# Low halves of shared blocks 5 to 8 from VectorE to GpSimd, and GpSimd's weight pieces moved to later attention sequences

### What does this kernel compute?

```python
x = x + tanh(g_xattn[0]) * xattn(layernorm(x), ctx, ctx, frac, ...)   # 16 sequences, 16 heads of 16
xf = layernorm(x).reshape(2048, 256)
top_w, top_i = top_k(xf @ gate_w + gate_b, 2)
gw = softmax(top_w)
for e in range(8):
    h = gelu(xf @ w1[e] + b1[e])                                      # 256 -> 1024
    out += combine[:, e:e+1] * (h @ w2[e] + b2[e])                    # 1024 -> 256
shared = gelu(xf @ ws1 + bs1) @ ws2 + bs2
x = x + tanh(g_ffn[0]) * (out + shared)
```

### What was edited?

GpSimd takes the low halves of blocks 1 to 8 in place of 1 to 4, with no weight pieces between them: its two last low halves of pieces (16 and 17) follow block 8. VectorE's routing is no longer interrupted by blocks 5 and 6, and it makes three payloads before its loop, which now begins at block 9. The 16 weight pieces of GpSimd beside the attention go to the sequences in `PIECE_IN` in place of one for each, and the loads of pieces follow. ScalarE waits in block 4 for piece 15 only, no longer for piece 16.

```diff
-LOWS_AT = (7, 10, 12, 14, 16, 18, 20, 21, 22, 23, 24, 26, 28, 30)
-ROWS_AT = (7, 8, 9, 10, 11, 12, 13, 14, 15, 16, 17, 18, 19, 20, 21)
+LOWS_AT = (9, 10, 12, 14, 16, 18, 20, 21, 22, 23, 24, 26, 28, 30)
+ROWS_AT = (9, 10, 11, 12, 13, 14, 15, 16, 17, 18, 19, 20, 21)
...
-POOL_SPLITS = range(1, 5)
+POOL_SPLITS = range(1, 9)
+PIECE_IN = (1, 3, 5, 6, 7, 8, 9, 9, 10, 11, 11, 12, 13, 13, 14, 15)
@@ sync, for b in range(2, B)
-                load_piece(b // 2, b % 2)
+                for m in range(2, NOW):
+                    if PIECE_IN[m - 2] + 2 == b:
+                        load_piece(m // 2, m % 2)
@@ gpsimd
             for b in range(B):
                 if b + 8 < B:
                     clip(b + 8)
-                piece(b // 2, b % 2)
+                mine = [m for m in range(NOW) if PIECE_IN[m] == b]
+                for m in mine[:1]:
+                    piece(m // 2, m % 2)
                 if b >= 2:
                     deviation2(b - 2)
                 if b + 7 < B:
                     split_difference(b + 7)
+                for m in mine[1:]:
+                    piece(m // 2, m % 2)
...
-                if m >= DEEP:
-                    piece_low(NOW // 2, m - DEEP)
+            for k in range(2):
+                piece_low(NOW // 2, k)
@@ scalar
                 if m < DEEP + 2:
-                    act.wait_ge(converted, NOW + m - DEEP)
+                    act.wait_ge(converted, NOW)
                     piece_high(NOW // 2, m - DEEP)
@@ vector
             normed_rows(1)
-            split_shared(POOL_SPLITS[-1] + 1)
             dve.wait_ge(rank_ps, 1)
...
-            split_shared(POOL_SPLITS[-1] + 2)
...
-            payload(0)
+            for b in range(3):
+                payload(b)
...
-            for m in range(POOL_SPLITS[-1] + 3, HC * GROUPS):
+            for m in range(POOL_SPLITS[-1] + 1, HC * GROUPS):
                 split_shared(m)
                 if m in ROWS_AT:
-                    payload(1 + ROWS_AT.index(m))
+                    payload(3 + ROWS_AT.index(m))
```

### Where does the old version spend its time?

The page is one execution under the profiler, slowest core; times in us unless marked ns, Lnnn a source line. Parts: engine busy times, 40 slices in busy tenths (PEclk is TensorE's granted clock), DMA queues, the critical chain, the costliest instruction groups (busy, mean ns, idle before and its releaser), DMA issues.

```text
span 473.9 us, 17350 instructions
## 1 busy us (share of the span) xinstructions
PE 452.7 (96%) x6382; PEld 385.4 (81%) x6399; DVE 356.3 (75%) x862; ACT 309.9 (65%) x860; POOL 246.2 (52%) x283
## 2 busy tenths in 40 slices
PE   7999999998999999789999999999999999999993
PEld 3566688897999977466667999999999999999993
DVE  4798788997999977889987786666566666665552
ACT  4997799998999995687886554433443344434440
POOL 4889999999556447077781022322232223222333
PEclk9999999998999999999999999999999999999998
DMA  8704446747656468126335753343223322332221
GB/s 297 273 24 96 94 129 162 223 133 215 185 154 191 138 212 321 47 80 225 121 118 117 177 153 55 46 62 50 46 44 56 55 44 44 55 46 41 31 27 18
DMA packets 58518, 54.52 MB, mean 115 GB/s; under 512 B 35616, under 2 KB 48992, under 8 KB 58336
## 3 DMA queue, kind: packets, MB, share of 16 engines
q1 hardware_dynamic: 51744, 44.79, 33.2%
q0 software_dynamic: 6720, 8.98, 10.2%
HBM read 30.94 MB, written 18.17 MB: 104 GB/s over the span
## 4 chain that ended last, share of the span: by engine, by line
PE 51%; POOL 13%; DMA 11%; ACT 10%; DVE 9%; issue 4%; SPq 1%; POOLq 0%; ACTq 0%; DVEq 0%
PE banks L1340 25%; PE bank L1340 24%; DMA out<-xrow,idu 7%; ACT W L783 4%; POOL W L640 3%; ACT W L789 2%; DMA d_dram<-W 2%; POOL W L632 1%; DMA W<-wproj 1%; POOL W L626 1%; PE bank L1447 1%; POOL W L617 1%; POOL W L616 1%; POOL W L618 1%; DVE hsplit L1115 1%
## 5 line engine op out<-in xcount | busy, mean ns | idle before, releaser
L929 ACT ACTIVATE hbuf<-banks,b1t 128x128 f32<-128x128 f32 (+1 forms) x320 | 86.3, 359 | 111.3 <-PE banks L1340 110.2
L716 POOL DMA_INDIRECT out<-xrow,idu x40 | 61.8, 1545 | 158.6 <-DVE xrow L1307 106.5
L1340 PE MATMUL bank<-W,xT 128*128 (+1 forms) x960 | 111.3, 273 | 0.0
L1340 PE MATMUL banks<-xrow,W 128*128 128x128 bf16 (+1 forms) x1920 | 102.3, 214 | 0.4 <-issue 0.3
L1340 PEld LDWEIGHTS banks<-xrow,W 128*128 x1920 | 98.6, 98 | 3.0 <-issue 2.0
L1340 PEld LDWEIGHTS bank<-W,xT 128*128 128x128 bf16 (+1 forms) x960 | 94.3, 100 | 8.3
L783 ACT ACTIVATE W<-banks,mx 128x128 f32<-128x128 f32 x256 | 69.9, 406 | 2.0 <-DVE mx L999 2.0
L1291 DVE TENSOR_TENSOR xT<-hbuf,xT 128x512 bf16<-128x512 f32 (+1 forms) x80 | 50.6, 633 | 2.7
L704 POOL DMA_INDIRECT xs_dram<-W,place x32 | 39.6, 1239 | 21.8 <-DVE W L1224 14.5
L1004 DVE TENSOR_TENSOR W<-bank,W 128x512 bf16<-128x512 f32 x64 | 44.0, 689 | 8.6 <-ACT W L789 7.2
L1289 DVE CAST xT<-hbuf 128x512 bf16<-128x512 f32 (+1 forms) x80 | 34.9, 436 | 14.9 <-ACT hbuf L929 13.9
(11 more groups left out here) (185 smaller groups left out, 720.5 us busy)
## 6 DMA issues: line engine op xcount, KB each, us to landing
stage<-wts SPq DMA_DIRECT2D x26, 512.0 KB, 4.1
W<-wts SPq DMA_DIRECT2D x10, 512.0 KB, 6.9
xs_dram<-hbuf SPq DMA_DIRECT2D x12, 396.0 KB, 5.0
W<-d_dram SPq DMA_DIRECT2D x32, 128.0 KB, 3.6
W<-ctxT SPq DMA_DIRECT2D x4, 512.0 KB, 6.2
xrow<-x SPq DMA_DIRECT2D x4, 512.0 KB, 8.5
d_dram<-W SPq DMA_DIRECT2D x16, 128.0 KB, 4.1
out<-xrow SPq DMA_DIRECT2D x4, 512.0 KB, 3.3
```

The source lines that it names most:

```text
L716: nc.gpsimd.indirect_dma_start(out, bass.IndirectOffsetOnAxis(idu[0:n, par, 0:1], axis=0), ysb[par][0][0:n], None, compute_op=ALU.add).the ...
L929: ins = nc.scalar.activation(hbuf[:, q, c * n:(c + 1) * n], bank[UPS * par + q][:, c * n:(c + 1) * n], ACT.Gelu, bias=b1t[:, par, UC * q + ...
L1340: return nc.tensor.matmul(o, a, b, start=start, stop=stop, **kw)
```

### How fast was the old version?

| what | value |
|---|---|
| median of 3 runs | 473.96 us (472.86 to 475.06) |
| the profiled execution's own time | 475.65 us |
| its span | 473.9 us |
| PE busy | 452.7 us (96%) |
| DVE busy | 356.3 us (75%) |
| ACT busy | 309.9 us (65%) |
| POOL busy | 246.2 us (52%) |
| mean granted TensorE clock | 0.992 |
| chain that ended last, by engine | PE 51%, POOL 13%, DMA 11%, ACT 10%, DVE 9% |

### What was expected?

It took GpSimd as saturated and ScalarE as almost full in the attention's first half, and late tile loads as limiting the shared gain. Gains of 2.5 + 0.3 = 2.8 us gave 471.2 us, range 467.3 to 474.6.

### Did it help?

Run time went up by 0.55%.

The changed kernel took 475.99 us (median of 20 runs, 473.53 to 481.28), the kernel before 473.12 us (20 runs, 471.31 to 476.51). The ratio is 1.0055 (95% interval 1.0033 to 1.0076): slower by about 0.5%, where 471.2 us was forecast. The ratio leaves out two of the 20 runs (481.12 and 481.28 us), which stand more than 1.5% above the fastest of their kernel. The two profiled executions say the opposite. The one of before took 475.65 us, 2.5 us above its kernel's median; the one of after took 473.28 us and is the fastest of its kernel.

A forecast was written before the change was run, and what follows sets the result against it.

The forecast's parts named there:

- The attention's gain: First half of the attention: freeing GpSimd in sequences 0, 2 and 4 removes ScalarE's 2.2 us of waits; counted 2.5 us.
- The shared blocks' gain: Shared blocks: rows for ScalarE about 3 us earlier, TensorE ending some 3.5 us earlier; 0.3 us left after waiting for loads.
- The late scatters: Behind block 8: first scatter moves from 202.38 to about 206.8, transposing loads from 254.90 to about 259.3, using up slack.
- The named rival: Scatters lose more than their late start, by payloads or full queues; tiles start 4 us later, 475.5 us; slower chance 0.08.

### Why the kernel became slower where faster was forecast

**The main cause.** GpSimd's queue does its work in order, and the change put the low halves (the fp32 values less their bf16 cast) of shared blocks 5 to 8, and then those of two weight pieces, ahead of its 32 scatters of token rows (indirect DMAs to memory). Counted from the start of the shared blocks, the first scatter moved from 21.79 to 27.65 us, 5.9 us later. The loads of the first expert tiles follow the last scatter. Of two traces of the changed kernel the first is its fastest execution (473.28 us) and the second lies at its median (476.09 us). In the second they were issued 3.8 us ahead of the first tile in place of 8.5, in a bunch with other loads, and TensorE lost 2.5 us in the first tiles (15.15 us from the first tile to the first output add, 12.64 before). Delaying the scatters of the kernel before by 5.4 us, with nothing else changed, made it 4.0 us slower (476.86 against 472.84), and its trace lost 3.2 us in the same place. With the two weight pieces' low halves put back between the blocks, the scatters were 2.7 us late, and 1.6 us were lost there.

**The second cause.** The shared blocks themselves took 1.2 us longer, since GpSimd's long operations held up VectorE just as ScalarE awaited its rows (below). Both together are 3.7 us from the start of the shared blocks to the first add (99.13 us against 95.41). Putting the two weight pieces' low halves back between the blocks works on both and gave 2.5 us back in the changed kernel (473.67 against 476.18); by the traces some 1.6 of it came through the shared blocks and 0.9 through the first tiles.

**The sum by parts.** Moving the weight pieces beside the attention, alone, took 471.76 us against 473.40. The change of the shared blocks alone took 478.75, and the whole change 476.18. So the change is a gain of 1.6 us and a loss of about 5 (4.4 on top of the moved pieces); the whole measured 2.8 us slower, which agrees within the intervals.

**The attention's gain: somewhat too large, and perhaps in part by another way.** The forecast counted 2.5 us for freeing GpSimd in the first sequences; 1.6 us was measured (interval 0.2 to 2.4). ScalarE's waits of 2.2 us for GpSimd are gone, as forecast. The trace overstates the gain at 4.2 us (the shared blocks begin at 176.43 in place of 180.59), for that execution of before had a stretch at a lower clock. From the windows (the number before the last two is the granted clock), before:

```profile
107.00:113.00 6.00, 4.63 (x109) 4.02 (x108) 4.88 (x10) 6.00 (x22) 5.72 (x7) 1.00 0.65 202
113.00:120.00 7.00, 7.00 (x118) 6.42 (x118) 4.95 (x9) 4.33 (x14) 4.95 (x6) 0.76 0.74 212
```

and the changed kernel, first trace:

```profile
107.00:113.00 6.00, 6.00 (x156) 5.60 (x154) 5.86 (x14) 6.00 (x21) 5.56 (x8) 1.00 0.55 168
113.00:120.00 7.00, 7.00 (x162) 6.52 (x161) 6.85 (x15) 7.00 (x24) 5.70 (x8) 1.00 0.85 242
```

A mean of 0.76 over seven microseconds is a mixture of the two levels, full clock (2.4 GHz) and half (1.2 GHz). TensorE had been idle for 1.4 of the six microseconds before. Of four traces with one piece in each sequence three show this dip, and one does not; there the shared blocks began at 177.49, within 1.6 us of all traces with moved pieces. TensorE's idle time ahead was 1.1 us in that one, and just as long in one of the three with the dip. None of the four with moved pieces shows it, and TensorE is not idle there.

So the clock is a second way to the gain, which the forecast did not count. Beside the run with the pieces moved alone, 14 of 29 executions of the kernel before had a mean granted clock of 0.995 or more, with a median of 472.3 us; the other 15 had 474.7. With the pieces moved 11 of 12 had such a clock, with a median of 471.8. At a like clock only some 0.6 of the 1.6 us are left. This sorting was made after the fact, and no run separates the waits from the clock.

**The shared blocks' gain: the step that failed.** The forecast was that with two low halves out of VectorE's routing the rows for ScalarE come 3 us earlier, ScalarE's wait of 2.56 us vanishes, and TensorE ends the shared blocks 3.5 us earlier; the wait for the late loads would take nearly all of that back and leave a gain of 0.3 us. That 0.3 us turned out as a loss of 4.4 to 5.4 us. The blocks took 1.2 us longer (first expert tile 83.98 us after their start in place of 82.77), and the wait grew to 4.05 us. Three things were missed.

- VectorE's low half of block 5 stood where VectorE had to wait for TensorE's ranks in any case. Without it VectorE idled 2.31 us there, since the rank product has a fixed place in TensorE's order. The first payload (the rows made ready for a scatter) was 1.4 us earlier, not 3.
- ScalarE no longer waits 1.17 us in block 4 for a piece's low half and, with a shorter wait for the first rows too, got to block 7's rows 2.9 us sooner, so it waited longer there for rows that came 1.4 us earlier.
- GpSimd's long operations stop VectorE's. The forecast priced each engine's work by itself. Beside the two low halves of 2.1 us and more each, VectorE's low half of block 9 took 2.30 us in place of 0.69, and a copy of two columns 2.09 in place of 0.16; 3.5 us were lost just as VectorE had to hand rows to ScalarE, which then waited 2.73 us in block 10. In before the same two low halves fell on VectorE's routing, where a cast took 1.19 us and a 128x128 operation 2.25; the stall was moved, not made. With the two put back, the shared blocks were as short as before (82.41 us), yet no more than 0.4 us shorter, so the forecast 3.5 us did not appear there either.

The lines of the first and the third point, first of before:

```profile
186.67 1.19 DVE L1149 CAST ixf<-W 128x32 f32<-128x32 uint32 x1
187.90 2.25 DVE L1152 TENSOR_TENSOR W<-cst,ixf 128x128 f32<-128x128 f32 x1
```

and of the changed kernel, first trace (the 0.49 us are those of two operations):

```profile
182.61 0.17 DVE L1156 CAST ixf<-W 128x32 f32<-128x32 uint32 x1
182.81 0.49 DVE L1159 TENSOR_TENSOR W<-cst,ixf 128x128 f32<-128x128 f32 x2
...
186.59 0.17 DVE L1173 TENSOR_SCALAR units_i<-bank 128x8 int32<-128x8 f32 x1 [2.31 <-PE bank L1346]
```

The Trainium skill, page "SBUF — State Buffer", section "SBUF: two separate sides", says that VectorE and GpSimd share one pair of ports under an exclusive lock, and that whichever starts first keeps the other fully blocked for a whole instruction, where VectorE's has two inputs in SBUF (and GpSimd's reads SBUF) or runs in a 2-port mode. The trace agrees with it: GpSimd's first operation began at 199.22, its 2.13 us and VectorE's own 0.69 behind them make 202.04, and VectorE's low half, which has two such inputs, ended at 201.90; the copy ended at 203.92, GpSimd's second operation at 203.89.

**The late scatters: named rightly, but set too early, and their cost misplaced.** The forecast had the first scatter 4.4 us late, and the slack of the tiles' loads as just used up by the shared blocks' gain. Against the shared blocks the scatters were 5.9 us late. Block 8's low half ended 1.1 us later than forecast (GpSimd waited 4.55 us for ScalarE ahead of it), and the two weight pieces' low halves took 4.67 us, not 4.28. In the second trace the loads moved with them by 5.9 us. The first tile itself then waited for nothing; the cost arose behind its first rows. There stand the table that VectorE's first splits need (0.94 us late) and the third tile's rows (2.13 us late). In before, issued 8.5 us ahead, none of it waited; issued 7.3 us ahead, as in the first trace of the changed kernel, none either; from 4.4 us down 1.6 to 3.2 us were lost.

**The named rival.** The forecast's strongest way to a slower kernel was that the scatters lose more than their late start, by payloads or full queues, so that the tiles start 4 us late; it had 475.5 us, and a slower kernel 8 in 100. The median is 475.99. The number is near, the way only in part: late scatters cost the time, but the first tile started 1.2 us late, through the shared blocks, and the rest was lost inside the first tiles. From the first scatter to the last it was 49.77 us in place of 48.13, with GpSimd never idle for more than the 0.3 us usual between two scatters.

**What stays open.** In six of eight traces two scatters in a row took 2.53 and 4.77 us against 1.0 to 1.9 for others. The kernel before has them too and can bear them. The fastest execution of the changed kernel is one without them, its loads were issued 3.6 us earlier against the shared blocks than in the second trace, and it lost nothing at the first tiles. What makes them long was not tried. The slower of two traces is not shown by an edit to be slower for this reason. The delay alone cost 4.0 us, and the shared part alone about 5, while their traces show 4.0 and 3.3 us more from the start of the shared blocks to the first add. The shared part's interval begins at 3.5 us, so some of its loss may lie elsewhere; its single trace, which has the clock dip too, does not say where.

### What carries over to other kernels?

Work moved onto an engine with idle time goes into that engine's queue: look for what stands behind it, and count the slack of that work's last consumer, not of its first. When work leaves a busy engine, check that it did not stand in a wait which remains. A single profiled execution can lie on the wrong side of its kernel's median by as much as the whole effect; compare stages from a mark inside each trace.

### What did the runs show of the hardware?

- A 128x2 copy of VectorE took 2.09 us in place of 0.16 beside a 2.1 us GpSimd operation, so even the smallest VectorE operations can be held up for a whole long one.
- GpSimd's chained operations of one column came 0.51 us apart beside a busy VectorE (10.24 us for 20), each between 0.21 and 1.05 us long. That VectorE held them up is likely, but was not tested.
- Two executions of the same kernel took 45.89 and 49.77 us from the first scatter's issue to the last. The main difference is two issues of 2.53 and 4.77 us against at most 1.91. Only the second lost 2.5 us at the first tiles, 20 us later.
